# Cross attention over 12544 keys: single heads per stage, and another order of work at its end

## The diff under test

A stage holds one head, not two: the first half of its keys (6272) in partitions 0 to 48 of the key buffer, the second half from partition 64. There are 16 stages of 13 units (the last with one tile of 128 keys in each half, not four) where there were 8 of 25, and the maxima run 13 + 3 units ahead. There are three key buffers of 6272 columns where there were two of 12544, and each stage's keys are loaded in two parts; the bytes of all stages together are the same. The queries are spread by fp32r products with selectors that GpSimd builds, first for two stages and then for the rest, which ScalarE copies; one copy of the queries serves both passes. The weights of the next parts are loaded before the attention. At the end the sums of the heads are gathered in five groups by products with fixed 0/1 matrices, which give the sum and the denominator in four row groups; the first four groups are gathered among the last stage's steps. The output projection then runs as 16 products in four row groups and four banks, with one reduction over the banks.

```diff
-NG = H // 2
 VW = HD + 1
 TILES = S // P
+HALF = S // 2
+HT = TILES // 2
 UT = 4
 UK = UT * P
-EU = -(-TILES // UT)
-EXPS = NG * EU
-CHUNK = 1792
-CHUNKS = S // CHUNK
+EU = -(-HT // UT)
+EXPS = H * EU
+PART_UNITS = 6
+PARTS = EU // PART_UNITS
+NKB = 3
...
+HEAD_GROUPS = [(0, 4), (4, 8), (8, 12), (12, 15), (15, 16)]
+
+
+def head_of(s):
+
+
+    return (s % 2) * (H // 2) + s // 2
+
+
+def part_tiles(c):
+    return c * PART_UNITS * UT, HT if c == PARTS - 1 else (c + 1) * PART_UNITS * UT
+
+
+def part_of_unit(u):
+    return min(u // PART_UNITS, PARTS - 1)
...
 def unit_tiles(u):
-    return range(UT * u, min(UT * u + UT, TILES))
+    return range(UT * u, min(UT * u + UT, HT))
...
-                cols = slice(c * CHUNK, (c + 1) * CHUNK)
-                if s >= 2:
-                    sp.wait_ge(c_sc, exp_at[EU * (s - 2) + ((c + 1) * CHUNK - 1) // UK][0] + 1)
+                lo, hi = (P * t for t in part_tiles(c))
+                if s >= NKB:
+                    last_unit = (hi - 1) // UK
+                    sp.wait_ge(c_sc, exp_at[EU * (s - NKB) + last_unit][0] + 1)
+                row = HD * head_of(s)
                 for at, which in ((0, 0), (HD, 1), (2 * HD + 1, 0)):
-                    for hh in range(2):
-                        row = 2 * HD * s + HD * hh
-                        sp.dma_start(k_stack[s % 2][64 * hh + at:64 * hh + at + HD, cols].bitcast(F32),
-                                     k_scratch[which, row:row + HD, cols]).then_inc(c_stack[s % 2][c], 16)
+                    for half in range(2):
+                        sp.dma_start(k_stack[s % NKB][64 * half + at:64 * half + at + HD, lo:hi].bitcast(F32),
+                                     k_scratch[which, row:row + HD, half * HALF + lo:half * HALF + hi]
+                                     ).then_inc(c_stack[s % NKB][c], 16)
 
             def load_values(s):
 
-                if s >= 2:
-                    sp.wait_ge(c_wt, EU * (s - 1))
-                sp.dma_start(vals[:, s % 2, :, 0:TILES * VW],
-                             v_scratch[2 * s:2 * s + 2].rearrange("h p c -> p h c")).then_inc(c_vals[s % 2], 16)
+                if s >= NKB:
+                    sp.wait_ge(c_wt, EU * (s - NKB + 1))
+                sp.dma_start(vals[:, s % NKB, 0:TILES * VW], v_scratch[head_of(s)]).then_inc(c_vals[s % NKB], 16)
 
             def fill(b):
 
-                for hh in range(2):
-                    row = 64 * hh + MAX_ROW
-                    sp.dma_start(k_stack[b][row:row + 1, :].bitcast(F32), ones_scratch).then_inc(c_fill[b], 16)
+                for half in range(2):
+                    row = 64 * half + MAX_ROW
+                    sp.dma_start(k_stack[b][row:row + 1, :].bitcast(F32), ones_scratch[:, 0:HALF]).then_inc(c_fill[b], 16)
 
             dve_s.wait(sp, "x1")
             sp.wait_ge(c_ones, 16)
-            fill(0)
-            for c in range(CHUNKS):
-                load_keys(0, c)
-            dve_s.wait(sp, "x3")
-            load_values(0)
-            fill(1)
-            for c in range(CHUNKS):
-                load_keys(1, c)
-            load_values(1)
-            for s in range(2, NG):
-                for c in range(CHUNKS):
+            for s in range(2):
+                fill(s)
+                for c in range(PARTS):
                     load_keys(s, c)
-                load_values(s)
-            sp.wait_ge(c_sc, exp_at[EU * (NG - 1) - 1][0] + 1)
-            sp.dma_start(x_o[:, :, :], x_o_in.rearrange("(k d) n -> d k n", d=HD)).then_inc(ld_xo, 16)
-            sp.dma_start(x_bo[:, :], x_bo_in).then_inc(ld_xo, 16)
             sp.dma_start(w1[:, :], l1_in).then_inc(ld_l1, 16)
             sp.dma_start(rows1[:, :], rows1_in).then_inc(ld_l1, 16)
             sp.dma_start(v_w[:, :], v_in).then_inc(ld_l1, 16)
+            dve_s.wait(sp, "x3")
+            load_values(0)
+            fill(2)
+            for c in range(PARTS):
+                load_keys(2, c)
+            load_values(1)
+            load_values(2)
+            for s in range(NKB, H):
+                for c in range(PARTS):
+                    load_keys(s, c)
+                load_values(s)
+            sp.wait_ge(c_sc, exp_at[EU * (H - 2) - 1][0] + 1)
+            sp.dma_start(x_o[:, :, :], x_o_in).then_inc(ld_xo, 16)
+            sp.dma_start(x_bo[:, :], x_bo_in).then_inc(ld_xo, 16)
...
-            for q in range(4):
-                last = product(bank[:, 6 + q // 2, (q % 2) * 2 * T:(q % 2 + 1) * 2 * T],
-                               [(part(const, CONST_COLS, "sel_high")[:, q * P:(q + 1) * P], q_h[:, :, :].bitcast(F32)),
-                                (part(const, CONST_COLS, "sel_low")[:, q * P:(q + 1) * P], q_l[:, :, :])])
+            pool_s.wait(pe, "selectors")
+
+            def stack_queries(j):
+                at = bank[:, 3, 0:2 * T] if j == 0 else bank[:, 4 + (j - 1) // 2, (j - 1) % 2 * 2 * T:((j - 1) % 2 + 1) * 2 * T]
+                return product(at, [(pick_high[:, j].rearrange("p f c -> p (f c)"), q_h[:, :, :]),
+                                    (pick_low[:, j].rearrange("p f c -> p (f c)"), q_l[:, :, :])])
+
+            pe_s.done(stack_queries(0), "q4_first")
+            for j in range(1, 8):
+                last = stack_queries(j)
             pe_s.done(last, "q4_stack")
 
-            head_rows = [slice(64 * hh, 64 * hh + HEAD_ROWS) for hh in range(2)]
+            half_rows = [slice(64 * half, 64 * half + HEAD_ROWS) for half in range(2)]
 
             def maximum(m):
 
                 s, u = divmod(m, EU)
                 wait_at(pe, c_red, max_freed(m))
-                if u == 0 and s < 2:
+                if m == 2:
+                    act_s.wait(pe, "q_rest")
+                if u == 0 and s < NKB:
                     pe.wait_ge(c_fill[s], 32)
-                lo, hi = u * UK, min(u * UK + UK, S)
-                if u == 0 or (hi - 1) // CHUNK > (lo - 1) // CHUNK:
-                    pe.wait_ge(c_stack[s % 2][(hi - 1) // CHUNK], 96 * (s // 2 + 1))
-                for hh, at in enumerate(max_banks(m)):
-                    last = nc.tensor.matmul(bank[:, at, 0:hi - lo], q_max[head_rows[hh], s, :],
-                                            k_stack[s % 2][head_rows[hh], lo:hi], start=True, stop=True)
+                lo, hi = u * UK, min(u * UK + UK, HALF)
+                if u == 0 or part_of_unit(u) > part_of_unit(u - 1):
+                    pe.wait_ge(c_stack[s % NKB][part_of_unit(u)], 96 * (s // NKB + 1))
+                for half, at in enumerate(max_banks(m)):
+                    last = nc.tensor.matmul(bank[:, at, 0:hi - lo], q_stack[half_rows[half], s, :],
+                                            k_stack[s % NKB][half_rows[half], lo:hi], start=True, stop=True)
                 last.then_inc(c_max, 1)
...
                     pe.wait_ge(c_exp, turn_at[s][0] + 1)
                 wait_at(pe, c_exp, exp_ring.free(n))
                 for t, k in enumerate(unit_tiles(u)):
-                    for hh in range(2):
-                        last = nc.tensor.matmul(bank[:, at + hh, t * T:(t + 1) * T],
-                                                k_stack[s % 2][head_rows[hh], k * P:(k + 1) * P],
-                                                q_stack[head_rows[hh], s, :], start=True, stop=True)
+                    for half in range(2):
+                        last = nc.tensor.matmul(bank[:, at + half, t * T:(t + 1) * T],
+                                                k_stack[s % NKB][half_rows[half], k * P:(k + 1) * P],
+                                                q_stack[half_rows[half], s, :], start=True, stop=True)
                 last.then_inc(c_sc, 1)
 
             def weigh(e):
@@ -982,22 +1004,36 @@
                 s, u = divmod(e, EU)
                 pe.wait_ge(c_exp, exp_at[e][0] + 1)
                 if u == 0:
-                    pe.wait_ge(c_vals[s % 2], 16 * (s // 2 + 1))
+                    pe.wait_ge(c_vals[s % NKB], 16 * (s // NKB + 1))
                     wait_at(pe, c_ev, s)
                 for t, k in enumerate(unit_tiles(u)):
-                    for hh in range(2):
-                        at = 32 * (2 * hh + k % 2)
-                        last = nc.tensor.matmul(bank[at:at + 32, SUM_BANK, 0:T],
-                                                vals[:, s % 2, hh, k * VW:k * VW + 32],
-                                                prob[:, e % NPB, hh, t * T:(t + 1) * T],
-                                                start=(k < 2), stop=(k >= TILES - 2))
+                    for half in range(2):
+                        at = 32 * (2 * half + k % 2)
+                        col = (half * HT + k) * VW
+                        last = nc.tensor.matmul(bank[at:at + 32, SUM_BANK, 0:T], vals[:, s % NKB, col:col + 32],
+                                                prob[:, e % NPB, half, t * T:(t + 1) * T],
+                                                start=(k < 2), stop=(k >= HT - 2))
                 last.then_inc(c_wt, 1)
 
-            dve_s.wait(pe, "q_max")
```

(153 more changed lines are left out.)

56 lines of the change are left out of this document (27 added, 29 removed).

## The computation

```python
def _L1_xattn_ref(q, k, v, Wq, bq, Wo, bo):
    E = D // H
    qp = (q @ Wq.T + bq).reshape(b, l, H, E)
    kp = (k @ Wq.T + bq).reshape(b, s, H, E)
    vp = (v @ Wq.T + bq).reshape(b, s, H, E)
    scale = 1.0 / np.sqrt(E)
    scores = jnp.einsum('blhe,bshe->bhls', qp, kp)
    attn = jax.nn.softmax(scale * scores, axis=-1)
    out = jnp.einsum('bhls,bshd->blhd', attn, vp)
    out = jnp.transpose(out, (0, 2, 1, 3)).reshape(b, l, H * E)
    return out @ Wo.T + bo
...
x = x + _L1_xattn_ref(_layernorm(x, axis=-1), ctx_1024, ctx_1024, ...)
```

## Baseline

| | before |
|---|---|
| median of 3 runs, us | 976.06 |
| profiled execution, us | 958.96 |
| its span, us | 957.2 |
| PE busy, us (share) | 823.9 (86%) |
| DVE busy, us (share) | 630.3 (66%) |
| ACT busy, us (share) | 526.9 (55%) |
| DMA queue q1: MB, share of 16 engines | 126.76, 54.8% |
| 420 to 560 us: granted clock; DMA share | 0.80 then 0.69; 0.60 |
| 600 to 700 us: PE, DVE, ACT busy; clock; DMA share | 98.43, 90.84, 70.69; 0.98; 0.91 |
| 700 to 800 us: PE, DVE, ACT busy; clock; DMA share | 93.02, 80.59, 61.52; 0.91; 0.85 |
| 860 to 870 us: PE, ACT busy; clock | 10.00, 8.61; 1.00 |
| 880 to 890 us: PE busy; clock | 10.00; 0.50 |
| 900 to 958 us: PE busy; clock | 35.56; 0.65 |

### Profiler output for the unedited kernel

The page is one execution under the profiler, slowest core; times in us unless marked ns, Lnnn a source line. Parts: engine busy times, 40 slices in busy tenths (PEclk is TensorE's granted clock), DMA queues, the critical chain, the costliest instruction groups (busy, mean ns, idle before and its releaser), DMA issues. The chain is left out here.

```text
span 957.2 us, 20558 instructions
## 1 busy us (share of the span) xinstructions
PE 823.9 (86%) x8266; PEld 657.4 (69%) x8266; DVE 630.3 (66%) x1181; ACT 526.9 (55%) x888; POOL 106.2 (11%) x117
## 2 busy tenths in 40 slices
PE   3999999999999999649759568999999989998756
PEld 3888878878788787439439326777777767776454
DVE  3666768878788788953143496989988977901241
ACT  2777787777878878612011004767766756783100
POOL 1323222222223222000000000000000000000010
PEclk9999999999999999779559855999999988998566
DMA  3376535755556445448670792899898896060000
GB/s 118 102 189 172 149 123 150 202 123 167 154 147 172 138 115 140 80 131 332 93 113 1 162 187 53 140 200 205 158 195 199 154 196 132 32 222 1 0 1 5
DMA packets 85519, 128.07 MB, mean 134 GB/s; under 512 B 11112, under 2 KB 75882, under 8 KB 84652
## 3 DMA queue, kind: packets, MB, share of 16 engines
q1 hardware_dynamic: 85424, 126.76, 54.8%
HBM read 87.15 MB, written 39.57 MB: 132 GB/s over the span
## 5 line engine op out<-in xcount | busy, mean ns | idle before, releaser
L1732 DVE TENSOR_REDUCE unit_max<-bank 128x1 f32<-128x512 f32 (+1 forms) x350 | 221.3, 675 | 38.3 <-PE bank L951 36.2
L1275 ACT ACTIVATE prob<-bank 128x1024 f32<-128x1024 f32 (+1 forms) x200 | 191.0, 1005 | 89.3 <-PE bank L975 88.7
L951 PE MATMUL bank<-k_stack,q_max 49*128 49x512 f32 (+1 forms) x400 | 109.4, 541 | 20.5 <-DVE unit_max L1728 11.4
L651 PE MATMUL bank<-hc_high,w_high 128*128 128x256 f32 x392 | 116.0, 296 | 8.6 <-POOL hc_low L1330 8.4
L975 PEld LDWEIGHTS bank<-q_stack,k_stack 49*128 49x128 f32 x1568 | 108.4, 197 | 16.9 <-issue 7.8
L990 PE MATMUL bank<-prob,vals 128*32 128x128 f32 x3136 | 113.2, 285 | 1.6 <-issue 1.6
L975 PE MATMUL bank<-q_stack,k_stack 49*128 49x128 f32 x1568 | 108.2, 277 | 4.4 <-issue 2.2
L651 PE MATMUL bank<-hc_low,w_high 128*128 128x256 f32 x392 | 111.3, 284 | 0.0
L651 PE MATMUL bank<-hc_high,w_low 128*128 128x256 f32 x392 | 111.0, 283 | 0.0
L1429 DVE SCALAR_TENSOR_TENSOR normed<-bank,b_centered,rstd_wide 128x256 f32<-128x256 f32 x196 | 85.3, 477 | 25.4 <-ACT rstd_wide L1146 25.4
L990 PEld LDWEIGHTS bank<-prob,vals 128*32 128x32 f32 x3136 | 83.6, 113 | 26.0 <-issue 21.3
(11 more groups left out here) (302 smaller groups left out, 1241.0 us busy)
## 6 DMA issues: line engine op xcount, KB each, us to landing
k_stack<-k_scratch SPq DMA_DIRECT2D x336, 112.0 KB, 5.3
vals<-v_scratch SPq DMA_DIRECT2D x8, 1666.0 KB, 8.8
v_scratch<-vst SPq DMA_DIRECT2D x12, 1088.0 KB, 9.7
hc_raw<-in_ctx_t SPq DMA_DIRECT2D x49, 256.0 KB, 3.1
k_scratch<-k_high SPq DMA_DIRECT2D x49, 256.0 KB, 3.4
k_scratch<-k_low SPq DMA_DIRECT2D x49, 256.0 KB, 3.6
w_ffn<-in_l SPq DMA_DIRECT2D x4, 1920.0 KB, 16.1
w_l<-in_l SPq DMA_DIRECT2D x6, 603.0 KB, 5.7
```

Of the source, the lines that this page charges most:

```text
L651: last = nc.tensor.matmul(out_ap, lhs, rhs, start=(n == 0), stop=(n == len(pairs) - 1))
L951: last = nc.tensor.matmul(bank[:, at, 0:hi - lo], q_max[head_rows[hh], s, :], k_stack[s % 2][head_rows[hh], lo:hi], start=True, stop=True)
L1275: A(prob[:, e % NPB, :, 0:width], bank[:, at:at + 2, 0:width], ACT.Exp).then_inc(c_exp, 1)
L1732: V.tensor_reduce(unit_max[:, s % 2, u, hh:hh + 1], bank[:, at[hh], 0:width], AX_X, ALU.max, negate=True).then_inc(c_red, 1)
```

## Expected

VectorE's maxima were to pace the first units, TensorE the steady stretch, TensorE and ScalarE the last stage. Terms -13, -13, +17, +12, +2, -3 and -7 us summed to -5, some -8 with a warmer clock: 967 us, range 942 to 988.

## Measured

The kernel now needs 6.1% more time.

The changed kernel takes 1017.56 us (median of 10 runs, 1008.53 to 1036.69) where the kernel before takes 968.13 us (10 runs, 948.46 to 989.64): a ratio of 1.061, 95% interval 1.054 to 1.067. It is 6% slower. The ratio compares, of each kernel, only the runs within 1.5% of its fastest, so it is not quite the ratio of the two medians (1.051).

A forecast was written before the change was run, and what follows sets the result against it.

The forecast's parts named there:

- Bytes stay the same: Whole kernel: the amount of data moved does not change; no time was put on it in the sum.
- way to a slower time: Stages: DMA engines fall behind, TensorE waits each stage, clock falls; three stretches give about 990 us; over 2% slower: 0.15.
- fewer lone maxima: Front of the attention: shorter stages shrink VectorE's maxima running alone by 12 units, -13 us.
- earlier queries: Front: first queries come about 3 us earlier, out of 6.02 us for which VectorE waits on their products.
- units moved into the steady stretch: Middle: 12.25 full units move from the two ends into the stretch paced by TensorE, +17 us.
- eight more changes of stage: Middle: 8 more stage changes at 1.3 to 1.9 us each, +12 us.
- short last units: Stages: the short last units add some 2 us.
- fewer lone exponentials: Back of the attention, last stage: exponentials running alone shrink by 12 units, -13 us.
- gathering heads: Last stage: gathering the heads adds some 6 us of TensorE.
- four products side by side and at a higher clock: End: projection of 13.72 us at clock 0.50 runs so; with transposes gone, about 8 us in place of 21.
- warmer clock behind the attention: After the attention's end: a warmer clock takes the total change from -5 us to some -8.

## Looking back

### Why the prediction was wrong

The prediction was 967 us, 9 us below the median of 976 us known then, with a range of 942 to 988 and a chance of 0.15 for a time over 2% slower; the kernel took 1018 us, 6% more than before.

**The main cause.** Each stage's keys are loaded in two parts with rows of 12288 or 12800 bytes, where the kernel before had seven parts with rows of 7168 bytes. These loads hold up the loads of TensorE's own instructions; TensorE then stands still for 1.9 to 3.2 us in the middle of a unit, six times in place of two, and its granted clock falls to 0.50 for 7 to 31 us after each. With four parts in place of two, and nothing else altered, the changed kernel took 959.9 us in place of 1017.6, and the 15 stages ahead of the last one 284 us in place of 332. The same coarseness in the kernel before (3136 columns a chunk in place of 1792) made that one 8.3% slower. So it is shown from both sides that the loads' coarseness is the cause.

That the way leads over late instructions is read from traces. The pauses stand where the program has no wait, the changed kernel's begin within 1.4 us of the start of an instruction packet and end 2.5 to 3.2 us behind that start, and each stands at the same place in TensorE's instructions counted by 256, which is one packet of 16384 bytes. There were six in the changed kernel, none with four parts, none without the key and value loads, and seven of over 1.5 us in the kernel before with coarse chunks. That a pause itself brings the clock down is only argued from the order of events, and it is not the whole of it: a pause of 2.15 us in the kernel before was followed by no half clock, and one stretch of 24 us at half clock, in the kernel without the loads, had no pause ahead of it.

The Trainium skill, in "Runtime: NRT & Kernel Launch", section "Instruction fetch mechanics", says that the sequencer refills its instructions in blocks of 16 KiB through a DMA queue of its own, and that this is "mostly hidden". By the trace, the blocks agree (66 packets, 1.08 MB on q8, the instruction queue). "Mostly hidden" agrees with the kernel before, where two of the stages' 35 packets brought a pause, and less with the coarse loads, where six of 37 did, at a loss of 6% of the kernel.

**The step that failed.** The prediction put "Bytes stay the same" and left the cost of coarser parts at zero. The bytes did stay the same, but the term measures 48 us in the profiled executions (332 us of stages with two parts against 284 us with four). By the estimate from step times at either clock, 32 to 33 us of it went through the clock; the pauses took 13.7 us together, where four parts have none.

**The rival.** The prediction's way to a slower time was that the DMA engines fall behind, TensorE waits at each stage and its clock falls as between 780 and 800 us of the kernel before, three times, for 990 us. The clock fell, but TensorE waited for its own code, not for keys, and the price, 51 us over the forecast, was twice the 23 us that three stretches gave. The stretch taken as a model was already of this kind: its half clock, from 782 to 799 us, goes with a pause of 3.19 us at 783.9 us behind an instruction packet.

**The front.** Up to the first stage's start, forecast 13 us less by fewer lone maxima and 3 us less by earlier queries; measured 17.1 us less, 3.3 us of it by the earlier first maximum (543.93 us, not 547.24) and 13.8 us behind it. Right, in both terms.

**The middle.** From the first stage's start to the last one's, forecast 17 us more for units moved into the steady stretch, 12 for eight more changes of stage and 2 for short last units, 31 in all. The changed kernel as it stands shows 73 us more. With four parts it is 284.5 - 259.4 = 25 us more. So these terms were 6 us too high, and the kernel before had lost 5.3 us of its 259.4 to its own two pauses, which the four-part kernel hasn't. The rest of the 73 is the term above.

**The last stage.** Forecast 13 us less by fewer lone exponentials and 6 us more for gathering heads; measured 5.7 us more. The gathering of the heads' sums was mis-sized: it was counted as TensorE's products only. TensorE also waits for a reciprocal on 128 x 512 elements of 3.36 us, four times (the last of them 2.56 us on 384 columns), before it gathers the next group. With copies of the same width (0.69 us) in their place, which leaves the division out, the last stage fell from 36.5 to 23.1 us: 10.0 us by the passes themselves, the rest with 10 us at half clock that the copies' last stage hasn't. The Trainium skill, in "Vector Engine (DVE) Microarchitecture Reference", section 3.2, says that the reciprocal is a chain of divisions over all eight slices of the pipe. The trace agrees that it is no ordinary pass: 3.36 us against 0.69 us for a copy of the same shape.

**The end.** From the last sums to the tokens, forecast 8 us in place of 21; measured 9.5 in place of 22.2. The size was right, but one of its two reasons was not: the projection was to run four products side by side and at a higher clock, and the clock was 0.50 as before. The side-by-side products alone took it from 13.72 to 4.6 us, as this window of the changed kernel has it:

```profile
934.40:939.00 4.60, 4.56 (x34) 3.50 (x34) 0.00 (x0) 0.00 (x0) 0.00 (x0) 0.50 0.02 4
```

The 3 us hoped for from a warmer clock behind the attention came to 0.2.

Without the coarse loads the sum is -17 + 25 + 6 - 13 = +1 us, as the four-part kernel's span shows (958.1 against 957.2 us): single-head stages as such neither gained nor lost here, as what they save at both ends goes into full units moved to the middle, more changes of stage and the reciprocals.

### What to carry to other kernels

Where TensorE runs long streams of small products, its instructions come by DMA as well, and a prefetch that never makes it wait for data can still make it wait for code: look for idle time laid to "issue" in the middle of a group without waits, and for the instruction queue's packets beside it. Keep the rows of a background load short and issue them in small amounts: here rows of 6 KB in four parts brought no pause, rows of 7 KB in seven parts of a stage twice as long brought two, and rows of 12 KB in two parts cost 6%. Which of the two counts for more is open: with short rows and the same amount at once the kernel took 991 us in the median of four runs (969 to 996). Count an operation that a chain waits for by its own measured time at its width: a reciprocal of 16 columns (0.25 us) says little of one of 512.

### What the runs showed of the hardware

- A pause of TensorE of 1.87 us was followed by 0.50 of the clock for 7 us at 602 us and for 31 us at 698 us, and one of 2.15 us in the kernel before by none: the pause by itself doesn't set whether the clock falls or for how long. Ahead of the 31 us stood another 7 us of half clock (687 to 694 us) with no pause before it.
- In the DMA records of the two traces a packet of 12288 bytes took 1.31 us in the median and one of 6144 bytes, with four parts, 0.52 us: the long one is slower for each byte as well. That isn't a matter of length alone: with short rows, but as much issued at once as with long ones, the packet of 6144 bytes took 0.66 us. The stages' traffic ran at 136 GB/s with the DMA engines 77% busy in two parts, and at 159 GB/s with 71% in four.
- Products with 16 rows each, placed in four row groups and four banks, did run side by side: 34 matmuls of 256 columns took 4.6 us, where the 32 of the kernel before took 13.72 us one behind another, both at a clock of 0.50.
- TensorE's instructions came in packets of 16384 bytes, one for 256 instructions, and it went on 1.4 to 1.7 us after the end of the packet that it stood still for (six pauses of the changed kernel).
